# A decoder kernel: attention's normalising factors by Newton steps on VectorE, and thought weights in truncated bfloat16 parts read in place

### What is the reference?

```python
def _L0_ffn_ref(x, ...):
    x_norm = layer_norm(x, in_gamma, in_beta)
    thought = x_norm[:, -1, :] @ agg_w + agg_b
    for _ in range(4):
        t = layer_norm(thought, pn_gamma, pn_beta)
        t = jax.nn.gelu(t @ d1_w + d1_b, approximate=False)
        thought = thought + (t @ d2_w + d2_b)
    broadcast = (thought @ bc_w + bc_b)[:, None, :]
    gate = jax.nn.sigmoid(x @ gate_w + gate_b)
    return layer_norm(x + gate * broadcast, out_gamma, out_beta)
...
def _rms_norm(x, w):
    v = jnp.mean(jnp.square(x.astype(jnp.float32)), axis=-1, keepdims=True)
    return (w * (x.astype(jnp.float32) * jax.lax.rsqrt(v + EPS))).astype(x.dtype)
...
q = _rms_norm((draft_hidden @ Wq.T).reshape(bsz, draft_len, H, HD), q_norm_w)
k = _rms_norm((kv_in @ Wk.T).reshape(bsz, total_len, KVH, HD), k_norm_w)
...
probs = jax.nn.softmax(jnp.einsum('bhqd,bhkd->bhqk', q, k) * SCALE, axis=-1)
```

### Which lines change?

Attention's three factor batches are computed on VectorE from an integer seed and three Newton steps, the first two with their scratch in PSUM. All other roots stay with GpSimd. In its order of work, the additions of the last query group move behind the scaling of keys 2 and 3. For the thought weights, the first bfloat16 part is no longer made: it is the upper half of each float32 word, read where it lies as every second bfloat16 element. The second part is read the same way out of the float32 rest; the third is its own bfloat16 tile. The vectors are split alike, so the second Gelu and one subtraction of each split go.

```diff
@@ -102,6 +102,34 @@
     for i in range(count + behind):
         body(i, lambda n, i=i: 0 <= i - n < count)
+
+
+NEWTON = 3
+
+
+def rsqrt_seed(v, link, out, half):
+
+    magic = 0x5F3759DF - (1 << 22)
+    link(v.tensor_scalar(out.bitcast(I32), half.bitcast(I32), -0.5, float(magic), ALU.mult, ALU.add))
+
+
+def rsqrt_wide(v, link, out, half, tmp):
+
+    part, _ = tmp
+    rsqrt_seed(v, link, out, half)
+    for _ in range(NEWTON):
+        link(v.tensor_tensor(part, out, out, ALU.mult))
+        link(v.scalar_tensor_tensor(out=part, in0=part, scalar=-1.0, in1=half, op0=ALU.mult, op1=ALU.mult))
+        link(v.scalar_tensor_tensor(out=out, in0=part, scalar=1.5, in1=out, op0=ALU.add, op1=ALU.mult))
+
+
+def rsqrt_through_psum(v, link, out, half, part):
+
+    rsqrt_seed(v, link, out, half)
+    for _ in range(NEWTON):
+        link(v.scalar_tensor_tensor(out=part, in0=half, scalar=-1.0, in1=out, op0=ALU.mult, op1=ALU.mult))
+        link(v.tensor_tensor(part, part, out, ALU.mult))
+        link(v.scalar_tensor_tensor(out=out, in0=part, scalar=1.5, in1=out, op0=ALU.add, op1=ALU.mult))
 class Roots:
@@ -195,6 +224,9 @@
         for _ in range(products):
             pe.matmul(self.psum[:, bank, 0:P], self.ones[:, :], self.ones[:, :], start=True, stop=True)
+
+    def tmp(self, n, parts=P):
+        return [self.rs_tmp[0:parts, k, 0:n] for k in range(2)]
 class PostNorm:
@@ -427,17 +458,14 @@
             def take_first(q):
                 w, piece = piece_at(q)
-                pool.wait_ge(first_made, q + 1)
-                if q >= PARTED:
-                    pool.wait_ge(sums_made, 2 * (q - PARTED + 1))
-                pool.tensor_tensor(w.rest[:, piece], w.rest[:, piece], w.parts[0][:, piece], ALU.subtract).then_inc(rest_made, 1)
+                (sh.thought_down if q >= PARTED else sh.thought_up).wait(pool)
+                pool.tensor_tensor(w.rest[:, piece], w.raw[:, piece], upper(w.raw[:, piece]), ALU.subtract).then_inc(rest_made, 1)
             def make_third(q):
                 w, piece = piece_at(q)
                 pool.wait_ge(rest_made, q + 1)
-                pool.wait_ge(second_made, q + 1)
-                pool.tensor_tensor(w.parts[2][:, piece], w.rest[:, piece], w.parts[1][:, piece], ALU.subtract).then_inc(third_made, 1)
+                pool.tensor_tensor(w.third[:, piece], w.rest[:, piece], upper(w.rest[:, piece]), ALU.subtract).then_inc(third_made, 1)
             pool.wait_ge(dtu_ready, len(HALVES))
             for n in range(1, MS):
@@ -582,20 +610,11 @@
                     for h, part in enumerate(HALVES):
                         act.wait_ge(gate_mm, h + 1)
                         act.activation(gate[:, part, :].rearrange("p m n -> p (m n)"), psum[:, Z + h, :], ACT.Copy).then_inc(z_kept, 1)
-                if n == 0:
-                    sh.thought_up.wait(act)
                 if n == SUMS_FROM:
                     sh.thought_down.wait(act)
-                if n < 2 * PARTED:
-                    w, piece = piece_at(n)
-                    act.activation(w.parts[0][:, piece], w.rest[:, piece], ACT.Copy).then_inc(first_made, 1)
                 if SUMS_FROM <= n < SUMS_FROM + HO:
                     c = n - SUMS_FROM
                     act.activation((acc, soft)[c // MC][:, c % MC, :], th.d2_w[:, c, :], ACT.Identity, accum_out=th.d2_mean[:, c:c + 1]).then_inc(sums_made, 1)
-                if SECOND_FROM <= n:
-                    w, piece = piece_at(n - SECOND_FROM)
-                    act.wait_ge(rest_made, n - SECOND_FROM + 1)
-                    act.activation(w.parts[1][:, piece], w.rest[:, piece], ACT.Copy).then_inc(second_made, 1)
             act.wait_ge(z_kept, 2)
             for part in HALVES:
                 act.activation(gate[:, part, :], gate[:, part, :], ACT.Silu).then_inc(gate_done, 1)
@@ -902,9 +921,14 @@
     w.d1, w.d2 = Triple(w, "f_d1", w.d1_w, KC, FH), Triple(w, "f_d2", w.d2_w, FH // P, DM)
     w.d1_bias, w.d2_bias, w.d2_mean = w.plain("f_d1_bias", [P, FH // P]), w.plain("f_d2_bias", [P, KC]), w.plain("f_d2_mean", [P, FH // P])
     w.d2_bias_mean = w.plain("f_d2_bias_mean", [P, 1])
-    w.beta, w.beta_parts, w.beta_rest = w.small[:, w.col["pn_b"]], w.plain("f_beta_parts", [P, KC, 3], BF16), w.plain("f_beta_rest", [P, KC])
+    w.beta, w.beta_parts = w.small[:, w.col["pn_b"]], w.plain("f_beta_parts", [P, KC, 3])
     w.BIAS = 5
     return w
+
+
+def upper(t):
+
+    return t.bitcast(BF16)[..., 1::2]
 class Triple:
@@ -914,9 +938,9 @@
     def __init__(self, group, name, raw, k, n):
         self.n = k * n
         flat = lambda t: t[:, :, :].rearrange("p k n -> p (k n)")
-        tiles = [group.plain(f"{name}_part{i}", [P, k, n], BF16) for i in range(3)]
-        self.rest = flat(raw)
-        self.tiles, self.parts = tiles, [flat(t) for t in tiles]
+        rest, third = group.plain(f"{name}_rest", [P, k, n]), group.plain(f"{name}_third", [P, k, n], BF16)
+        self.raw, self.rest, self.third = flat(raw), flat(rest), flat(third)
+        self.tiles = [upper(raw[:, :, :]), upper(rest[:, :, :]), third]
 def ahead_moe(sh, ctx):
@@ -939,7 +963,7 @@
     for m in range(n_out):
         for k in range(n_in):
             for i, part in enumerate(w.tiles):
-                mm = pe.matmul(out[:, m, :], part[:, k, m * P:(m + 1) * P], column[:, k, :],
+                mm = pe.matmul(out[:, m, :], part[:, k, m * P:(m + 1) * P], upper(column[:, k, :]),
                                start=k == 0 and i == 0, stop=k == n_in - 1 and i == 2)
     return mm
@@ -952,11 +976,10 @@
     return mm
-def split_column(v, link, full, parts, rest):
-
-    link.mark(v.tensor_tensor(rest, full, parts[:, :, 0], ALU.subtract))
-    link(v.tensor_tensor(parts[:, :, 1], full, parts[:, :, 0], ALU.subtract))
-    return v.tensor_tensor(parts[:, :, 2], rest, parts[:, :, 1], ALU.subtract)
+def split_column(v, link, column):
+
+    link(v.tensor_tensor(column[:, :, 1], column[:, :, 0], upper(column[:, :, 0:1])[:, :, 0], ALU.subtract))
+    return v.tensor_tensor(column[:, :, 2], column[:, :, 1], upper(column[:, :, 1:2])[:, :, 0], ALU.subtract)
@@ -1093,15 +1116,16 @@
         col, small = a.col, a.small
         gate, mixed = sb("f_gate", [P, NT, DM]), sb("f_mixed", [P, NT, DM])
         thought = sb("f_thought", [P, KC])
-        cen, sq, u, biased = (sb("f_" + n, [P, KC]) for n in ("cen", "sq", "u", "biased"))
+        cen, sq, biased = (sb("f_" + n, [P, KC]) for n in ("cen", "sq", "biased"))
         last_and_beta = sb("f_last_and_beta", [P, KC, 2])
-        u_rest, u_parts = sb("f_u_rest", [P, KC]), sb("f_u_parts", [P, KC, 3], BF16)
+        u_parts = sb("f_u_parts", [P, KC, 3])
         sq_sum, thought_sum, mean, dot = (sb("f_" + n, [P, 1]) for n in ("sq_sum", "thought_sum", "mean", "dot"))
         two_rs = sb("f_rs", [P, 2])
         rs, other_rs = two_rs[:, 0:1], two_rs[:, 1:2]
         agg_bias, down = sb("f_agg_bias", [P, KC]), sb("f_down", [P, KC])
-        pre, hid, hid_rest, dots = (sb("f_" + n, [P, HC]) for n in ("pre", "hid", "hid_rest", "dots"))
-        hid_parts = sb("f_hid_parts", [P, HC, 3], BF16)
+        pre, dots = sb("f_pre", [P, HC]), sb("f_dots", [P, HC])
+        hid_parts = sb("f_hid_parts", [P, HC, 3])
+        hid = hid_parts[:, :, 0]
         s = sh.sem
         v_link = s("f_v_link")
         u_ready, sq_ready, thought_summed, pre_ready, hid_ready, dot_ready, thought_ready = (s("f_" + n) for n in (
@@ -1196,8 +1220,7 @@
             came.take(act, came.order[1])
             for i in range(K_STEPS):
                 act.wait_ge(pre_ready, i + 1)
-                act.activation(hid[:, :], pre[:, :], ACT.Gelu).then_inc(gelu_done, 1)
-                act.activation(hid_parts[:, :, 0], pre[:, :], ACT.Gelu).then_inc(gelu_done, 1)
+                act.activation(hid, pre[:, :], ACT.Gelu).then_inc(gelu_done, 1)
             act.wait_ge(gate_mm, NT)
             act.activation(gate[:, :, :].rearrange("p t n -> p (t n)"), psum[:, GATE, :], ACT.Sigmoid).then_inc(gate_ready, 1)
             norm.scalar(act)
@@ -1242,9 +1265,8 @@
             link(minus_mean(cen[:, :], thought[:, :]))
             for i in range(K_STEPS):
                 squares()
-                link.mark(v.tensor_tensor(u[:, :], cen[:, :], vec("pn_g"), ALU.mult))
                 link(v.tensor_tensor(u_parts[:, :, 0], cen[:, :], vec("pn_g"), ALU.mult))
-                split_column(v, link, u[:, :], u_parts, u_rest[:, :]).then_inc(u_ready, 1)
+                split_column(v, link, u_parts).then_inc(u_ready, 1)
                 link.mark(v.tensor_tensor(biased[:, :], cen[:, :], a.d2_bias[:, :], ALU.add))
                 link.mark(v.tensor_tensor(mean[:, :], mean[:, :], a.d2_bias_mean[:, :], ALU.add))
                 root = norm_factor(i + 4)
@@ -1253,10 +1275,10 @@
                 roots.wait(v, root)
                 v.scalar_tensor_tensor(out=pre[:, :], in0=pre[:, :], scalar=rs, in1=a.d1_bias[:, :],
                                        op0=ALU.mult, op1=ALU.add).then_inc(pre_ready, 1)
```

(34 more changed lines are left out.)

### Where does the old version spend its time?

One profiled execution on the slowest core, in us unless ns is written; L12 is line 12 of the kernel. 1 busy time (PEld: TensorE's weight loads), 2 busy tenths in 40 slices (PEclk: granted clock), 3 DMA queues, 4 the chain that ended last, 5 costly groups with the idle time before them and its releaser, 6 DMA issues. The chain is left out here.

```text
span 418.9 us, 6654 instructions; the slowest of 8 cores (411.8 to 418.9 us)
## 1 busy us (share of the span) xinstructions
PE 360.3 (86%) x2298; PEld 279.0 (67%) x2298; DVE 264.2 (63%) x613; ACT 242.0 (58%) x548; POOL 192.2 (46%) x170
## 2 busy tenths in 40 slices
PE   7957877899899369686998989899999698999994
PEld 5642222398787248575887878788796397987673
DVE  1479999967454517998596788765355665432412
ACT  2698776503201056846659768877636487982321
POOL 0049999825301043694967767674215562000000
PEclk9887999999755559897899989999989989999998
DMA  6389800008900034511452842653009740000000
GB/s 138 153 208 246 267 0 1 0 10 243 339 37 3 0 94 149 137 53 50 117 126 85 205 87 91 132 113 84 1 2 311 215 96 2 0 2 2 0 0 13
DMA packets 27878, 39.91 MB, mean 95 GB/s; under 512 B 16076, under 2 KB 17900, under 8 KB 26733
## 3 DMA queue, kind: packets, MB, share of 16 engines
q1 hardware_dynamic: 27845, 39.49, 34.7%
HBM read 37.70 MB, written 0.21 MB: 90 GB/s over the span
## 5 line engine op out<-in xcount | busy, mean ns | idle before, releaser
L1888 DVE SCALAR_TENSOR_TENSOR s_acc<-psum,s_conv,s_acc 128x255 f32<-128x255 f32 (+2 forms) x96 | 38.8, 473 | 14.2 <-ACT s_acc L1702 13.9
L384 POOL TENSOR_TENSOR m_drive<-m_dtu,m_b_all 128x1024 f32<-128x1024 f32 x15 | 36.3, 2425 | 24.5 <-DVE m_dtu L639 24.5
L134 POOL TENSOR_TENSOR rstd<-rstd,root_power 128x2 f32<-128x2 f32 (+1 forms) x7 | 4.5, 641 | 87.3 <-DVE rstd L121 87.3
L512 PE MATMUL psum<-m_read,ident 128*128 128x512 f32 x64 | 33.3, 647 | 12.1 <-DVE m_read L663 12.1
L652 DVE TENSOR_TENSOR_SCAN m_state<-psum,m_drive 128x1024 f32<-128x1024 f32 x16 | 36.5, 2281 | 0.6 <-ACT psum L578 0.6
L1632 PE MATMUL psum<-s_ring_out,s_yg 128*128 128x256 f32 x128 | 33.8, 411 | 3.5 <-DVE s_yg L1943 3.5
L578 ACT ACTIVATE psum<-m_dt,m_a 128x255 f32<-128x255 f32 x64 | 26.6, 462 | 9.3 <-DVE m_state L652 9.3
L1632 PEld LDWEIGHTS psum<-s_ring_out,s_yg 128*128 128x128 f32 x128 | 25.3, 205 | 7.5 <-issue 4.1
L512 PEld LDWEIGHTS psum<-m_read,ident 128*128 128x128 f32 x64 | 11.4, 197 | 27.0 <-DVE m_read L663 18.2
L1702 ACT ACTIVATE s_acc<-psum,s_conv 128x256 f32<-128x256 f32 x32 | 16.2, 558 | 15.1 <-PE psum L142 9.1
L1839 POOL TENSOR_TENSOR s_sq_sum<-s_sq_sum,s_sq 128x512 f32<-128x512 f32 x15 | 20.8, 1388 | 7.7 <-ACT s_sq L1756 7.6
(11 more groups left out here) (377 smaller groups left out, 1059.1 us busy)
## 6 DMA issues: line engine op xcount, KB each, us to landing
s_ring_in<-in_s_w_in SPq DMA_DIRECT2D x32, 256.0 KB, 3.8
x_w_gu<-in_x_w_gu SPq DMA_DIRECT2D x1, 4224.0 KB
s_ring_out<-in_s_w_out SPq DMA_DIRECT2D x16, 256.0 KB, 4.2
x_w_dn<-in_x_w_dn SPq DMA_DIRECT2D x1, 2112.0 KB
f_d_w<-in_f_d_w SPq DMA_DIRECT2D x2, 1024.0 KB, 12.6
m_b_all<-m_bc_dram SPq DMA_DIRECT2D x4, 512.0 KB, 8.2
s_w_bc<-in_s_w_bc SPq DMA_DIRECT2D x1, 2048.0 KB, 10.6
a_w_q<-in_a_w_q SPq DMA_DIRECT2D x1, 2048.0 KB, 16.8
```

The source lines that it names most:

```text
L384: return eng.tensor_tensor(drive[:, n % SLOTS, :, :], dtu[:, :, :], b_all[:, n, :].unsqueeze(1).broadcast_to([P, MC, TOK]), ALU.mult)
L512: mm = pe.matmul(psum[:, Y + h, :], sh.ident[:, :], read[:, n % 2, part, :].rearrange("p m n -> p (m n)"), start=False, stop=n == MS - 1, ...
L1888: ins = v.scalar_tensor_tensor(out=dst[:, f, back:SEQ], in0=bank(b)[:, f, 0:SEQ - back], scalar=k.conv[:, row, SK - 1 - back:SK - back], i ...
```

### How fast was the old version?

| | |
|---|---|
| time, median of 3 runs | 418.23 us (416.04 to 418.67) |
| profiled execution | 420.61 us |
| its span on the slowest core, core 6 | 418.9 us |
| spans of the 8 cores | 411.8 to 418.9 us |
| busy on that core: TensorE, its weight loads | 360.3 us (86%), 279.0 us (67%) |
| VectorE, ScalarE, GpSimd | 264.2, 242.0, 192.2 us |

### Faster or slower?

The edit saved 0.67% of the run time.

| | before | after |
|---|---|---|
| time, median | 418.07 us (416.04 to 418.67, 6 runs) | 413.91 us (413.5 to 417.77, 6 runs) |
| ratio after to before | | 0.9933 (0.9909 to 0.9956) |
| profiled execution, slowest core's span | 420.61 us, 418.9 us | 413.78 us, 411.8 us |
| busy: TensorE, VectorE, ScalarE, GpSimd | 360.3, 264.2, 242.0, 192.2 us | 359.0, 266.7, 233.4, 184.1 us |

The account below looks back on a forecast made before the run. The prediction took three serial stretches to set the gain: attention 2 us, thought steps 1.2 us and scan 0.5 us, in sum 3.7 us. That gives 414.5 us, range 411.5 to 424, if weight loads stay as fast.

Parts of the forecast that it names:

- faster by over 1%: Whole kernel: chance 0.40, against 0.36 for within 1% and 0.24 for slower by over 1%.
- Attention, 2 us forecast: Attention's three factor batches: VectorE's chain replaces idling for GpSimd's powers, 0.6 us each, a little more on the second.
- The Newton chain: Attention: eleven dependent small VectorE operations, starting 0.20 us apart, take about 2.3 us, somewhat more where reading PSUM.
- the idle time (2.91 us): Attention: VectorE idles 2.91 us for GpSimd's first power, 3.01 us for the third; the second should be alike.
- Thought steps, 1.2 us forecast: Four thought steps: each loses one Gelu and a dependent operation in two splits, 0.3 us a step.
- Scan, 0.5 us forecast: Scan: the cast ahead of VectorE's single 0.58 us wait for ScalarE goes, giving 0.5 us.
- The other casts of ScalarE: Casts other than the one ahead of the scan's wait: they leave an engine that isn't the limit.
- The risk, strided weight loads at 56 or 107 ns: Thought weight loads: 107 ns costs 20 us (435 us), 56 ns 7 us (422 us); fast case little above one in two.

### Why was the prediction right?

It gave 414.5 us with a gain of 3.7 us; 413.91 us was measured, 0.67% (0.44 to 0.91) less than before by the ratio. The time and the direction were right. The sum was made of terms that were mis-sized in both directions, and that it came so close is partly luck: attention gave 1.4 us more than its term where TensorE had its full clock, the thought steps gave 0.8 us less than theirs, and a loss of 0.33 us had no term. The outcome that the prediction held the likeliest, faster by over 1%, didn't come by the ratio.

**The main cause** of the shorter time is that attention's factors no longer wait for GpSimd. With this part of the change alone, the stretch from the first rotated query to the last score maximum fell from 52.82 to 49.38 us and the median span of the cores with a mean granted clock above 0.88 by 3.7 us; with the thought weights' part alone that span fell by 0.5 us and the stretch stayed at 52.81 us.

**Attention, 2 us forecast, 3.44 us where TensorE had its full clock.** The Newton chain was sized well: eleven dependent operations at 0.20 us, 2.3 us forecast, 2.24 measured. What it replaced was sized too small. The prediction set the idle time (2.91 us) against it; the distance from VectorE's request to its next instruction is what goes, and that was 3.07, 3.40 and 3.16 us, so the three batches gave 0.83, 1.16 and 0.88 us. The second is the largest because GpSimd's power stood behind two additions until 326.72 us while VectorE had asked at 324.99 us, and the request itself took 0.57 us beside one of them. Another 0.58 us was missed altogether: moving the last query addition behind the scaling of the keys freed a small VectorE multiplication of the 0.58 us that it lost beside GpSimd. The timelines of the kernel before, VectorE's (second request, second answer, the multiplication) and GpSimd's (the power, the addition):

```profile
324.99 0.57 DVE L121 TENSOR_SCALAR a_rs<-a_ms 128x8 f32<-128x8 f32 x1
...
328.39 0.17 DVE L2302 TENSOR_SCALAR a_q_scale<-a_rs 128x4 f32<-128x4 f32 x1 [2.84 <-POOL a_rs L134]
...
342.06 0.74 DVE L2321 TENSOR_TENSOR a_bias<-a_neg_max,a_q_scale 128x1 f32<-128x1 f32 x1
```

```profile
326.72 1.64 POOL L134 TENSOR_TENSOR a_rs<-a_rs,root_power 128x8 f32<-128x8 f32 x1
...
341.50 1.28 POOL L2058 TENSOR_TENSOR a_q_rot<-a_q_rot,a_q_t 128x512 f32<-128x512 f32 x1 [2.67 <-DVE a_q_t L2275]
```

With that addition put back at its old place, and nothing else changed, the stretch was 0.59 us longer.

**Part of it didn't arrive in the profiled execution.** On six of its eight cores the stretch between the second query scale and the first score maximum was 3.19 to 3.90 us instead of 2.49. The table by stretch after, core 0 and then core 4 (stretch, length, busy TensorE, its loads, VectorE, ScalarE, GpSimd, granted clock, DMA share, GB/s):

```profile
314.00:316.00 2.00, 2.00 (x8) 1.16 (x8) 1.90 (x8) 1.14 (x7) 1.07 (x2) 0.81 0.93 287
316.00:318.00 2.00, 2.00 (x13) 1.63 (x12) 1.79 (x10) 1.15 (x8) 2.00 (x2) 0.81 0.90 270
```

```profile
314.00:316.00 2.00, 2.00 (x10) 1.24 (x9) 2.00 (x7) 1.18 (x9) 1.70 (x2) 1.00 1.17 389
316.00:318.00 2.00, 2.00 (x17) 1.81 (x16) 1.69 (x11) 1.30 (x8) 1.82 (x2) 1.00 0.55 147
```

TensorE was busy throughout on both. At a granted clock of 0.81, a mean between its two levels, four query projections took 2.10 us on core 1; at 1.00 they take 1.72 us, as the first row below shows. Cores 4 and 5, at 1.00, kept 2.49 us and had the whole 3.44 us. On core 1, the slowest, the chain that ended last runs through TensorE alone up to the first scores:

```profile
310.56 1.72 PE psum L2111 x4
...
317.54 2.10 PE psum L2111 x4
...
322.29 2.10 PE psum L2111 x4
324.40 0.25 PE psum L168
```

In the kernel before, TensorE stood idle for 1.66 us ahead of the first scores:

```profile
329.81 0.50 PE L140 MATMUL psum<-a_k_f_hi,a_q_f_hi 128*128 128x512 f32 x1 [1.66 <-DVE a_k_f_lo L2306]
```

The new order uses that slack up, so at the lower clock TensorE sets the time. Why the clock was lower there on six cores isn't shown. In the kernel before it was 1.00 there on all 8 cores. In two kernels with the whole change that ran on another chip (one with the extra Gelu on top, one with the addition moved back) it was 1.00 too, and all cores kept 2.48 to 2.50 us.

**Thought steps, 1.2 us forecast, 0.42 us measured.** This is the step that failed. It took every operation that goes as time that goes: one dependent operation of each split and one Gelu per step. The split of the column for the up product gave 0.14 us in each of the first three steps and nothing in the fourth, where TensorE's side products stand ahead of the up product. The Gelu and the second split gave nothing: after the up product's sum the dot product began 0.34 us earlier in the first step and 0.10 us earlier in the others, and the distance from it to the mean that VectorE takes from TensorE grew by the same 0.34 and 0.10 us. The kernel before, VectorE, first step: 1.07 us from the dot product to that mean, where it was 1.40 or 1.41 us after.

```profile
115.67 0.17 DVE L1257 SCALAR_TENSOR_TENSOR f_dots<-f_hid,f_d_mean 128x8 f32<-128x8 f32 x1 [0.38 <-ACT f_hid_parts L1200]
...
116.74 0.16 DVE L1261 TENSOR_TENSOR f_biased<-f_biased,psum 128x2 f32<-128x2 f32 x1 [0.52 <-PE psum L951]
```

TensorE's side products, at 1.2 GHz, fill that gap. With a second Gelu put back, 0.10 us a step, the four steps took 25.84 us, unchanged; for the second split no run was made, but even in the kernel before it ended at 116.22 us, ahead of TensorE's taking the dot product's column at 116.28 us. The rest of the 0.34 us in the first step lies between VectorE's sum of the up product and its next instruction (0.45 us before, 0.22 us after); its cause isn't shown.

**Scan, 0.5 us forecast, 0.52 us measured.** The starts of the first two scans lie 2.87 us apart before and 2.35 us after, by the medians; it is 2.27 to 2.37 us on every core of the four kernels with the thought weights' part and 2.63 to 2.89 us on those of the two without. The length of the whole scan shows this less well, because on two to five cores of every kernel VectorE waits another 0.4 to 1.9 us for TensorE behind the fifth and sixth scans. The other casts of ScalarE (242.0 to 233.4 us busy) brought nothing more, since between the scans VectorE has no other wait for ScalarE.

**The risk, strided weight loads at 56 or 107 ns, didn't come.** A product follows the last by 27 to 28 ns with or without the stride, the 48 weight loads of the first up product take 1.33 to 1.36 us before and after, and from the down product's start to its sum the steps keep their length: VectorE reads the sum 1.28 us after it takes in the mean, before and after.

**A loss that wasn't forecast, 0.33 us,** stands behind the scans. GpSimd's power for the first layer norm starts 0.68 us after VectorE asks for it instead of 0.34; the timeline of after, VectorE's request and its next row with the wait, then GpSimd's power, and behind them the same request and power before:

```profile
86.63 0.17 DVE L149 TENSOR_SCALAR rstd<-mean_var 128x2 f32<-128x2 f32 x1
...
88.06 0.74 DVE L256 TENSOR_SCALAR x_tok<-x_tok,mean_var,rstd 128x256 f32<-128x256 f32 x2 [1.26 <-POOL rstd L162]
```

```profile
87.31 0.71 POOL L162 TENSOR_TENSOR rstd<-rstd,root_power 128x2 f32<-128x2 f32 x1 [10.29 <-DVE rstd L149]
```

```profile
89.03 0.17 DVE L121 TENSOR_SCALAR rstd<-mean_var 128x2 f32<-128x2 f32 x1
...
89.37 0.72 POOL L134 TENSOR_TENSOR rstd<-rstd,root_power 128x2 f32<-128x2 f32 x1 [6.79 <-DVE rstd L121]
```

It comes with the thought weights' part (29.86 us with that part alone, 29.50 with the Newton part alone). What causes it is open; no run was made for it. GpSimd's longer idle time alone (10.29 us against 6.79 us) doesn't explain it: later powers of both kernels start 0.08 us after the request ends although GpSimd was idle for 10.3 us ahead of them.

### What carries over to other kernels?

What a hand-over to another engine costs is the distance from the request to the requester's next instruction, with the other engine's queue at that moment in it, and not the idle time alone. An operation taken out of a dependent chain pays only where no third engine's own work fills the gap: look at what that engine does between the two ends before adding up the savings. When an addition of GpSimd can run at several places, put it where VectorE reads PSUM or nothing, and not beside small operations that take their operands from SBUF.

### What did the runs show of the hardware?

A bfloat16 weight tile of 128 x 128 read with a stride of two elements loads as fast as a packed one, 28 ns each at a granted clock of 0.50; eight float32 loads took 215 ns each at 0.53. A VectorE multiplication of one column with both operands in SBUF took 0.76 us beside a GpSimd addition and 0.16 us alone, and a scaling of 8 columns with its one tile in SBUF took 0.57 us instead of 0.16, while small operations with an operand in PSUM kept their 0.17 us beside such an addition. Small dependent VectorE operations start about 0.20 us apart (eleven in 2.24 us).
